# Pruned FFN rows turned by a DMA transpose and multiplied as f16 halves

### What is the reference?

```python
def _layer1_ffn(h, w_gate, w_up, w_down):     # h: 1024 x 256, I = 1024
    t = silu(h @ w_gate) * (h @ w_up)
    g = t.reshape(-1, 256, 4)                 # groups of 4 hidden values
    _, idx = jax.lax.top_k(jnp.abs(g), 2)     # the two largest stay
    t = (g * mask(idx)).reshape(-1, 1024)
    return t @ w_down                         # w_down: 1024 x 256
...
x = x + gb * _layer1_ffn(_layernorm(x) * (1 + cb) + sb, ...)
```

### Which lines change?

The down weights are loaded in four staged parts and split into f16 halves (scaled by 1024) by ScalarE and VectorE, like the gate and up weights, in steps 16 to 22; before, they were loaded as f32 and used so. For tiles 0 to 6, ScalarE writes the high half of the pruned rows (step 2), GpSimd the low half (step 3), into the buffer `tb`, and in step 4 SyncE's queue issues one DMA transpose of both halves (128 x 2048, f16) into `hsT`. The last tile keeps its eight TensorE transposes; ScalarE copies the high half from PSUM and VectorE subtracts it for the low half. The down product of every tile is 24 matmul calls on f16 halves with 256 columns where it was 8 calls in f32.

```diff
--- before.py
+++ after.py
@@ -127,19 +127,20 @@
     5: {"PE": [("shout", 6)]}, 6: {"A": [("shout", 6), ("combine", 6)]},
     7: {"PE": [("shout", 7)]}, 8: {"A": [("shout", 7), ("combine", 7)]},
 }
-SPLIT_AT = range(0, 16, 2)
-OUTPUT_PARTS_AT = range(-1, 23, 2)
+SPLIT_AT = range(0, 24, 2)
+OUTPUT_PARTS_AT = range(-1, 15, 2)
 
 BESIDE = {
     0: {"PE": [("wo", -1, 0), ("wo", -1, 1)], "A": [("sparse", -2, 1)], "B": [("shift", 0, 3)],
         "POOL": [("sum", 0, 3), ("tableC", 1)]},
     1: {"PE": [("gate", 0, 0), ("wo", -1, 2)], "ACT": [("half", 0, 3)], "A": [("sparse", -2, 2)], "POOL": [("tableE", 1)]},
-    2: {"PE": [("wo", -1, 3), ("qp", 1, "k")], "ACT": [("gate", 0, 0)], "POOL": [("rest", 0, 3)], "SP": [("qk", 0, 3)]},
+    2: {"PE": [("wo", -1, 3), ("qp", 1, "k")], "ACT": [("hs", -2), ("gate", 0, 0)], "POOL": [("rest", 0, 3)], "SP": [("qk", 0, 3)]},
     3: {"PE": [("hsT", -2, 0), ("hsT", -2, 1)], "ACT": [("square", 1, "k")], "A": [("att", -1), ("stats", "ln4", -1)],
-        "B": [("turn", 1, "k")], "POOL": [("scale", 1, "k")]},
-    4: {"PE": [("gate", 0, 1)], "ACT": [("hsT", -2, 0), ("hsT", -2, 1)], "B": [("norm", "ln4", -1), ("shift", 1, "k")],
-        "POOL": [("rstd", "ln4", -1), ("sum", 1, "k")]},
+        "B": [("turn", 1, "k")], "POOL": [("hs", -2), ("scale", 1, "k")]},
+    4: {"PE": [("gate", 0, 1)], "ACT": [("hsT", -2, 0), ("hsT", -2, 1)],
+        "A": [("hsT", -2, 0), ("hsT", -2, 1)], "B": [("norm", "ln4", -1), ("shift", 1, "k")],
+        "POOL": [("rstd", "ln4", -1), ("sum", 1, "k")], "SP": [("hs", -2)]},
     5: {"PE": [("qp", 1, 0), ("h4T", -1)], "ACT": [("gate", 0, 1), ("half", 1, "k")]},
     6: {"PE": [("down", -2)], "ACT": [("square", 1, 0), ("h4T", -1)], "B": [("turn", 1, 0)],
         "POOL": [("rest", 1, "k"), ("scale", 1, 0)], "SP": [("qk", 1, "k")]},
@@ -176,6 +177,8 @@
             for work in placed:
                 at = TILE_AT.get(work[0], 1)
                 i = t + work[at]
+                if {"hs": i == NT - 1, "hsT": i < NT - 1}.get(work[0]):
+                    continue
                 if 0 <= i < NT and not (t == 0 and work[at] == 0 and work[0] in ("qp", "square", "turn", "scale")):
                     works.setdefault(eng, []).append((*work[:at], i, *work[at + 1:]))
         for eng, placed in LEAD.get(n, {}).items():
@@ -207,6 +210,7 @@
 
 W_SCALE = 2.0 ** 10
+HS_SCALE = 2.0 ** 2
 Q_SCALE, K_SCALE = 2.0 ** 2, 2.0 ** -2
 P_SCALE, V_SCALE = 2.0 ** 14, 2.0 ** 2
 PAIRS = ((0, 0), (1, 0), (0, 1))
@@ -357,14 +361,16 @@
         r = Region(moe_at, words)
         wo = r.take(HQ * D).rearrange("p (h n) -> p h n", h=HQ)
         w_gu = r.take(2 * KD * FF).bitcast(F16).rearrange("p (w v k j g) -> p w v k j g", w=2, v=2, k=KD, j=4)
-        wdown = r.take(FF // P * D).rearrange("p (k n) -> p k n", k=FF // P)
+        wdown = r.take(FF // P * D).bitcast(F16).rearrange("p (v k n) -> p v k n", v=2, k=FF // P)
         sg = r.take(FF)
         tb = r.take(FF)
         hs_1 = arena[:, r.at - 2 * FF:r.at - 2 * FF + KH * 512]
         rope_t = r.take(2 * 512).rearrange("p (s h d) -> p s h d", s=2, h=4)
-        hsT = r.take(FF).rearrange("p (k t) -> p k t", k=FF // P)
+        hsT_words = r.take(FF)
+        hsT = hsT_words.bitcast(F16).rearrange("p (v k t) -> p v k t", v=2, k=FF // P)
+        hs_halves = tb.bitcast(F16).rearrange("p (v n) -> p v n", v=2)
         h4T = r.take(D).bitcast(F16).rearrange("p (v k t) -> p v k t", v=2, k=KD)
-        cmp_w = hsT[:, :, :].rearrange("p k t -> p (k t)").bitcast(BF16).rearrange("p (c g) -> p c g", c=8)
+        cmp_w = hsT_words.bitcast(BF16).rearrange("p (c g) -> p c g", c=8)
 
         r = Region(l1_acts, moe_at)
         kT = r.take(HKV * T).bitcast(F16).rearrange("p (v h t) -> p v h t", v=2, h=HKV)
@@ -506,6 +512,7 @@
         p_turned = [sem(f"p_turned_{b}") for b in range(3)]
         ffn_full, ffn_hi, ffn_split = [sem(f"ffn_full_{b}") for b in range(2)], sem("ffn_hi"), sem("ffn_split")
         h4_split = sem("h4_split")
+        hs_hi, hs_split, hs_turned = sem("hs_hi"), sem("hs_split"), sem("hs_turned")
         rsum_scaled = sem("rsum_scaled")
         wo_read, g_scaled = sem("wo_read"), sem("g_scaled")
         x_att, x_out = sem("x_att"), sem("x_out")
@@ -518,6 +525,9 @@
             eng.wait_ge(p_turned[n % 3], 16 * (n // 3 + 1))
 
         def ffn_part(n):
+            if n >= 8:
+                staged_k = ffn_staged[n % 2].rearrange("p (k n) -> p k n", k=2)
+                return staged_k, [wdown[:, v, 2 * n - 16:2 * n - 14, :] for v in range(2)]
             w, k, half = n // 4, n // 2 % 2, n % 2
             staged_g = ffn_staged[n % 2].rearrange("p (g j) -> p j g", j=4)
             return staged_g, [w_gu[:, w, v, k, :, half * P:(half + 1) * P] for v in range(2)]
@@ -587,6 +597,10 @@
                 w, k, half = n // 4, n // 2 % 2, n % 2
                 if n >= 2:
                     sp.wait_ge(ffn_split, n - 1)
+                if n >= 8:
+                    sp.dma_start(ffn_staged[n % 2].rearrange("p (k n) -> p k n", k=2),
+                                 wdown_d.rearrange("(b p j) n -> j p b n", b=2, j=4)[n - 8]).then_inc(ffn_full[n % 2], 16)
+                    return
                 sp.dma_start(ffn_staged[n % 2], (wgate_d, wup_d)[w][k * P:(k + 1) * P, half * 512:(half + 1) * 512]
                              ).then_inc(ffn_full[n % 2], 16)
 
@@ -595,12 +609,8 @@
                     load_ffn(n)
 
             def load_output_part(j):
-                if j < 8:
-                    sp.dma_start(wo[:, 2 * j:2 * j + 2, :], wo_d.rearrange("(h p) n -> p h n", p=P)[:, 2 * j:2 * j + 2, :]
-                                 ).then_inc(loaded["wo"], 16)
-                else:
-                    sp.dma_start(wdown[:, 2 * j - 16:2 * j - 14, :],
-                                 wdown_d.rearrange("(b p j) n -> j p b n", b=2, j=4)[j - 8]).then_inc(loaded["wffn"], 16)
+                sp.dma_start(wo[:, 2 * j:2 * j + 2, :], wo_d.rearrange("(h p) n -> p h n", p=P)[:, 2 * j:2 * j + 2, :]
+                             ).then_inc(loaded["wo"], 16)
 
             def turn_p(n):
                 i, b = n // HQ, n % 3
@@ -628,8 +638,12 @@
                 for work in works.get("SP", ()):
                     if work[0] == "qk":
                         turn_qk(work)
-                    elif work[0] == "ffn" and work[1] + 2 < 8:
+                    elif work[0] == "ffn" and work[1] + 2 < 12:
                         load_ffn(work[1] + 2)
+                    elif work[0] == "hs":
+                        sp.wait_ge(hs_split, work[1] + 1)
+                        sp.dma_start_transpose(hsT.rearrange("p v k t -> p (v k) t"), hs_halves.rearrange("p v n -> p (v n)")
+                                               ).then_inc(hs_turned, 16)
                     elif work[0] == "store":
                         i = work[1]
                         sp.wait_ge(x_out, i + 1)
@@ -974,7 +988,6 @@
                 elif kind == "gu":
                     c = rest[0]
                     if i == 0 and c == 0:
-                        pe.wait_ge(loaded["wffn"], 64)
                         pe.wait_ge(ffn_split, 8)
                     pe.wait_ge(h4_split, i + 1)
                     ps = claim(work).rearrange("p (j g) -> p j g", j=2)
@@ -992,11 +1005,18 @@
                         last = nc.tensor.transpose(ps[:, a * P:(a + 1) * P], sg[:, b * P:(b + 1) * P], ident)
                     last.then_inc(is_filled(work), 1)
                 elif kind == "down":
-                    for g in range(2):
-                        taken(pe, ("hsT", i, g))
+                    if i == 0:
+                        pe.wait_ge(ffn_split, 12)
+                    if i + 1 < NT:
+                        pe.wait_ge(hs_turned, 16 * (i + 1))
+                    else:
+                        for g in range(2):
+                            taken(pe, ("hsT", i, g))
                     ps = claim(work)
                     for m in range(FF // P):
-                        last = mm(ps[:, 0:D], hsT[:, m, :], wdown[:, m, :], m == 0, m == FF // P - 1)
+                        for a, b in PAIRS:
+                            last = mm(ps[:, 0:D], hsT[:, a, m, :], wdown[:, b, m, :], m == 0 and (a, b) == PAIRS[0],
+                                      m == FF // P - 1 and (a, b) == PAIRS[-1])
                     last.then_inc(is_filled(work), 1)
 
             for n, works in steps:
@@ -1259,7 +1279,7 @@
                 elif kind == "gu" and rest[0] % 2 == 0:
                     half = rest[0] // 2
                     if i:
-                        eng.wait_ge(sparse_ready, sparse_no(i - 1))
+                        eng.wait_ge(hs_turned, 16 * i)
                     landed(eng, work)
                     ac(tb[:, half * 512:(half + 1) * 512], ps, ACT.Tanh, scale=0.5 / W_SCALE).then_inc(gu_tanh, 1)
                 elif kind == "ffn":
@@ -1269,12 +1289,14 @@
                 elif kind == "abs":
                     taken(eng, ("gu", i, 3))
```

(25 more changed lines are left out.)

### What does the profiler show before the change?

The page is one execution under the profiler, slowest core; times in us unless marked ns, Lnnn a source line. Parts: engine busy times, 40 slices in busy tenths (PEclk is TensorE's granted clock), DMA queues, the critical chain, the costliest instruction groups (busy, mean ns, idle before and its releaser), DMA issues.

```text
span 757.8 us, 14813 instructions
## 1 busy us (share of the span) xinstructions
PE 666.0 (88%) x5082; PEld 475.9 (63%) x5082; DVE 565.1 (75%) x1210; ACT 448.0 (59%) x1213; POOL 308.6 (41%) x395
## 2 busy tenths in 40 slices
PE   5999998998777768789989899999999999999884
PEld 4546666687335546457667567667767776777653
DVE  4687776747356885888888779888888997987633
ACT  2765552343237666775766675866868677678321
POOL 2005775600576445546455437336533732310000
PEclk9989999699988989999999999999999999999997
DMA  9202800834224544444444544665656565775600
GB/s 319 81 0 84 305 1 27 262 128 145 64 51 103 132 116 103 97 84 75 98 102 85 105 91 98 125 100 96 135 111 126 121 136 120 136 146 129 111 7 8
DMA packets 220459, 82.67 MB, mean 109 GB/s; under 512 B 197377, under 2 KB 214629, under 8 KB 220384
## 3 DMA queue, kind: packets, MB, share of 16 engines
q1 hardware_dynamic: 218464, 78.62, 44.9%
q0 software_dynamic: 768, 2.06, 0.9%
q10 hardware_dynamic: 1152, 1.05, 0.4%
HBM read 29.30 MB, written 4.19 MB: 44 GB/s over the span
## 4 chain that ended last, share of the span: by engine, by line
PE 43%; DVE 17%; issue 11%; POOL 9%; ACT 9%; DMA 8%; SPq 3%; ACTq 0%; DVEq 0%; POOLq 0%
PE psum L657 41%; DMA arena<-arena 5%; DVE arena L1624 2%; ACT arena L1183 2%; DVE arena L1633 2%; DVE arena L1682 1%; SPq L623 1%; DMA arena<-dtb 1%; ACT arena L1194 1%; POOL arena L1919 1%; DVE arena L1692 1%; DVE arena L1641 1%; DMA x<-in_x 1%; ACT arena L1244 1%; POOL arena L1793 1%
## 5 line engine op out<-in xcount | busy, mean ns | idle before, releaser
L657 PE MATMUL psum<-arena 128*128 128x128 f16 (+6 forms) x4598 | 617.5, 293 | 64.1 <-ACT arena L1183 19.2
L657 PEld LDWEIGHTS psum<-arena 128*128 128x128 f16 (+2 forms) x4598 | 420.4, 122 | 231.0 <-issue 72.8
L1194 ACT ACTIVATE arena<-arena 128x128 f16<-128x128 f32 (+7 forms) x128 | 99.5, 777 | 109.6 <-DVE arena L1629 85.3
L1633 DVE SCALAR_TENSOR_TENSOR arena<-arena 128x128 f16<-128x128 f32 (+7 forms) x128 | 114.2, 893 | 38.0 <-ACT arena L1194 36.9
L1624 DVE TENSOR_REDUCE arena<-psum 128x1 f32<-128x128 f32 (+7 forms) x128 | 94.8, 741 | 17.6 <-PE psum L657 17.5
L1183 ACT ACTIVATE arena<-psum,arena 128x128 f32<-128x128 f32 (+7 forms) x128 | 94.2, 736 | 12.8 <-DVE arena L1624 12.6
L1791 POOL TENSOR_SCALAR ln_t<-ln_mv 128x1 f32<-128x1 f32 (+1 forms) x28 | 7.6, 272 | 96.4 <-DVE ln_mv L1315 95.2
L1244 ACT ACTIVATE arena<-psum 128x128 f32<-128x128 f32 x160 | 41.6, 275 | 6.9 <-PE psum L657 6.8
L1924 POOL TENSOR_TENSOR dtb<-arena,route 128x512 f16<-128x512 f32 x21 | 24.9, 1187 | 47.4 <-ACT route L1252 47.4
L1919 POOL TENSOR_TENSOR arena<-arena 128x512 f32<-128x512 f32 x24 | 38.6, 1608 | 10.2 <-DVE arena L1682 9.7
L1793 POOL TENSOR_TENSOR arena<-arena,half_neg 128x4 f32<-128x4 f32 x40 | 41.0, 1026 | 3.3
(11 more groups left out here) (194 smaller groups left out, 815.3 us busy)
## 6 DMA issues: line engine op xcount, KB each, us to landing
arena<-in_W SPq DMA_DIRECT2D x16, 352.0 KB, 6.8
arena<-in_wqkv SPq DMA_DIRECT2D x20, 256.0 KB, 2.9
arena<-arena SPq DMA_TRANSPOSE x134, 3.2
arena<-in_W SPq DMA_DIRECT2D x8, 256.0 KB, 4.8
arena<-in_wo SPq DMA_DIRECT2D x8, 256.0 KB, 3.0
arena<-in_wmod SPq DMA_DIRECT2D x3, 512.0 KB, 5.7
arena<-in_W_in SPq DMA_DIRECT2D x1, 1156.0 KB, 9.7
x<-in_x SPq DMA_DIRECT2D x2, 512.0 KB, 5.8
```

The lines of the kernel that those rows point to most:

```text
L657: return nc.tensor.matmul(out, lhsT=lhsT, rhs=rhs, start=start, stop=stop)
L1194: ac(ph[:, n % 2, 0:keys(n)], pr[:, n % 2, 0:keys(n)], ACT.Copy, scale=rinv[:, n % 4:n % 4 + 1]).then_inc(p_hi, 1)
L1633: stt(ph[:, n % 2, keys(n):2 * keys(n)], pr[:, n % 2, 0:keys(n)], rinv[:, n % 4:n % 4 + 1], ph[:, n % 2, 0:keys(n)], ALU.mult, ALU.subtrac ...
```

### How fast was the old version?

| | before |
|---|---|
| median of 3 runs | 759.44 us |
| profiled execution, its own time | 759.59 us |
| its span in the profile | 757.8 us |
| TensorE (PE) busy | 666.0 us, 88% |
| VectorE (DVE) busy | 565.1 us, 75% |
| ScalarE (ACT) busy | 448.0 us, 59% |
| GpSimd (POOL) busy | 308.6 us, 41% |
| chain that ended last | PE 43%, DVE 17%, issue 11%, POOL 9%, ACT 9%, DMA 8% |

### What was predicted before the run?

The prediction took TensorE to set the loop's time. Its terms, 759.4 - 13 (work leaving TensorE) + 3.5 (some 3 us queue delay, perhaps 0.5 us weight splits), gave near 750 us: predicted 750.0, range 745 to 757.

### Did it help?

Slower: a run takes 1.9% more time than it did.

The changed kernel takes 774.62 us (median of 4 runs, 771.60 to 777.06), where the kernel before took 759.09 us in the same comparison (758.34 to 761.36). The ratio is 1.0188, with a 95% interval of 1.0152 to 1.0225: slower by 15.5 us, where 750 us had been forecast.

What follows compares the result with a forecast made beforehand.

Steps and rivals of the forecast that it cites:

- What leaves TensorE leaves the time: In the loop: TensorE sets the time, so its savings, about 2 us in each of six tiles, 12 us in all, arrive.
- The price of an f16 matmul with 256 columns: Down product: about 0.125 us each, so sixteen f32 records (4.0 us) become 24 f16 ones (3.0 us), 1.0 us less.
- GpSimd's low half: Pruned rows' low half: named only as what the DMA queue's new transpose stands behind or waits for; no price of its own.
- The delay by the DMA queue: One more transpose delays the heads behind it by up to 3.4 us; some 3 us reaches TensorE in late tiles.
- The strongest way to a slower kernel: In all seven tiles the in-order queue waits for GpSimd's half, then its own 3.4 us: about 766 us; slower 0.09.
- The last tile's "call it nothing": Last tile's down product: f16 saves some 0.5 to 1 us, VectorE's low half ahead of it costs about 0.7.

### Why was the prediction wrong?

The main cause of the slower time is a GpSimd subtraction that had been given no price. For each of tiles 0 to 6 GpSimd now writes the low f16 half of the pruned rows (128 x 1024), 2.13 to 2.73 us at a time. VectorE instructions that read two operands from SBUF and start beside it are held up: in tile 6 the split of a head's probabilities took 2.94 us against 1.14, and in tile 4 an addition took 1.91 us against 0.43. VectorE's product that frees a PSUM buffer for the next four heads comes late, and TensorE waits for it up to 3.4 us (14.8 us in all, where it was 3.8). Behind two of the three waits of over 3 us for it, TensorE also worked at a lower granted clock, 0.58, for some 4 us. With that subtraction cut to 8 columns of 1024, the kernel took 1.0073 of the time of the one before instead of 1.0188, 8.7 us less (4.5 to 13), and the long instruction and the long wait were gone.

Step by step:

- **"What leaves TensorE leaves the time" was wrong, and it is the step on which the forecast of a gain rested.** It was read from a busy share of 98 to 100% in two late stretches. The kernel before with six of eight transposes and a quarter of each down product left out had 14.3 us less busy time on TensorE, and was only 0.36% faster (0.05 to 0.68%), 2.7 us. In its profiled execution TensorE had 10.2 us less busy time between the end of the first head's scores and that of the last's (419.6 against 429.8), and that stretch was 1.6 us shorter. The changed kernel with all its new work on the pruned rows cut to a small part had 12.9 us less busy time on TensorE, as much as forecast, and was no faster (1.0032). With less work TensorE waits for a gated product of VectorE's, which waits for ScalarE, and ScalarE in one place for a transpose in the DMA queue. That these form a loop in which each has little slack is the reading of a few such places in the traces; no run made VectorE or ScalarE faster. A busy share near 100% showed that TensorE had no long idle stretch, and not that all the others could go faster.
- **The price of an f16 matmul with 256 columns was too low.** It was taken as half of a 512-column one, 0.125 us, and so the down product's 4.0 us in f32 were to become 3.0. The kernel before already had 75 such matmuls, at 0.168 us each (12.6 / 75). The profile's groups give 33.9 us less f32 for eight tiles (87.9 - 54.0), 4.2 each, and 25.4 us more f16 for seven (38.0 - 12.6), 3.6 each, in part at the lower clock. That is 0.6 us saved for each tile instead of 1.0. TensorE's busy time in all fell by 8.2 us (666.0 - 657.8), where some 13 were forecast.
- **GpSimd's low half was taken as off the path.** It came up only as something that the in-order DMA queue might wait for. What it did was to hold up VectorE.
- **The delay by the DMA queue was mis-sized and put in the wrong tiles.** Forecast were 3 us, in the late tiles, from a transpose as long as the heads', 3.4 us. In the queue the new one took 1.3 to 3.9 us, 2.1 in the median. With the transpose cut to a sixteenth the kernel took 1.0102 of the time before, 0.86% or 6.5 us less than the changed kernel, with an uncertainty of 2 to 11 us. What the traces show of it lies in tiles 2 and 3. Their steps are short, the turned rows land after the down product is due, and TensorE waits 2.8 and 3.2 us, once more followed by slow matmuls. That cut left the 3.25 us wait for the gated product in tile 5 as it was. The strongest way to a slower kernel had been given as 766 us, by the queue alone in all seven tiles. The kernel became slower than that. Between the scores of the first head and of the last, in one execution each, the transpose weighed 2.6 us and GpSimd's half 9.3; by the times alone, 6.5 and 8.7 us, their order is not clear of noise.
- **The lower clock behind a wait was not counted.** With the transpose cut, 24 matmuls took 3.52 us at a granted clock of 0.59 behind a wait of 3.25 us, where 24 of the same kind took 2.14 us at 1.00 a little earlier.
- **The last tile's "call it nothing" held.** From its transposes to the end of its down product it took 8.70 us, where it was 8.45.

With GpSimd's half, ScalarE's half and the transpose cut together the kernel came to 1.0032, so these three explain 1.56 of the 1.88% by which the changed kernel is slower, 11.8 us. With the PSUM buffers put back in their old rotation as well it took 1.0038, which is the same within some 4 us. Still open is why the kernel with these cuts is 0.7% slower than the one before with less work for TensorE (1.0032 against 0.9964, some 5 us). In its trace the lag builds up in tiles 1 to 4 (6.7 us) and not in tiles 5 to 7 (-0.2 us). ScalarE and VectorE now split the down weights in tile 1, which may be a part, but no run left those splits out. Nor was the f16 product tried with the TensorE transposes kept in all tiles. ScalarE's earlier copy alone was not separated from noise.

The Trainium skill, "Advanced Engine Details and Errata", section "VectorE Performance Modes", says that VectorE's second SBUF port is shared with GpSimd, and that GpSimd instructions and VectorE instructions of the two-port kind block each other. No row tells in which mode VectorE's instructions ran here, but the trace agrees that the two engines block each other: an addition of two SBUF operands took 1.91 us beside the subtraction and 0.43 us elsewhere, while one that read PSUM and SBUF kept its 0.41 us. Where VectorE's split had begun first, in tile 4, it kept its pace (0.88 us) and the subtraction took 2.73 us instead of 2.13.

### What carries over to other kernels?

In a pipeline where several engines are busy most of the time (here 58.72, 52.88 and 44.40 us of 60 for TensorE, VectorE and ScalarE), take work from the busiest one in a throw-away kernel before paying for it with work on the others: here 14 us less of it gave 2.7 us. Price a GpSimd elementwise instruction by what VectorE's two-SBUF-operand instructions would do in its time. To put it where VectorE reads PSUM or is idle would follow from this, but was not tried. Look for the price of a matmul form in the trace of the kernel as it is before working it out from another form. When a transform moves to a queue, check it in the tiles with the shortest steps, since the consumer's place in the step order was fixed for the longer ones.

### What did the runs show of the hardware?

VectorE's instructions with two SBUF operands that start beside a GpSimd tensor_tensor on f32 don't merely slow down, they end 0.3 to 1.1 us after it, which is less than their own length alone. In tile 4 of the changed kernel VectorE's split (L1655) began first and ran at its own pace, an addition with a PSUM operand (L1727) was not held up, and the one without (L1729) was:

```profile
472.74 0.88 DVE L1655 SCALAR_TENSOR_TENSOR arena<-arena 128x640 f16<-128x640 f32 x1 [1.24 <-ACT arena L1214]
472.89 2.73 POOL L1953 TENSOR_TENSOR arena<-arena 128x1024 f16<-128x1024 f32 x1
473.54 0.42 DVE L1727 TENSOR_TENSOR xtmp<-psum,g_row 128x256 f32<-128x256 f32 x1
473.99 1.91 DVE L1729 TENSOR_TENSOR x<-x,xtmp 128x256 f32<-128x256 f32 x1
```

A single wait of some 3 us was at times enough to bring TensorE's granted clock down for the work behind it: behind 3.06 us idle it was 0.58 over 4.09 us and then 1.00; behind 3.23 us idle it was 0.70 over 5.77 us (the row below). The length of the wait does not decide it alone. In tile 4 TensorE stood idle for 3.35 us in the same place in two kernels: behind it the changed kernel had 1.00 over 4 us, and the one with the transpose cut 0.57.

```profile
422.83:428.60 5.77, 5.77 (x42) 4.34 (x43) 3.58 (x6) 2.77 (x8) 2.85 (x3) 0.70 0.50 105
```

The Trainium skill, "TensorE: Matmul & The Clock Gate", section "What's actually happening", describes the half rate as the default that activity lifts. The trace has both levels: from 503 to 505 us, in the work behind another wait, the granted clock was 0.50, and in most stretches it is 1.00.
